# A two-phase delta-rule attention kernel: early first loads, another layout of the second phase's arrays, rounding first on GpSimd

## The edit

- The arrays of both phases are laid out in another order. `am` of the last iteration gets room of its own (the room of `kh` and `qh`, once their last readers are done); `tx` is split into two arrays.
- SyncE: the row stores of `mrow` come ahead of those of `xt` and `v` in every iteration. The loads of window 0 (`are`, `lb`, `kt`, `v`, `ad`) are issued within the last iteration; the block stores of the last two iterations come after the first two windows' loads.
- GpSimd: the rounding of a weight block stands first in the iteration, not behind `qd`; the clearing of `tx` is done in iterations 12 and 13, and the clearing of the state inside the first inverse.
- ScalarE, VectorE: the wait for all of the first phase's stores is put off (ScalarE) or dropped (VectorE).

```diff
-        def load_wide(w):
+        def load_lb(w):
             b = w % 2
             e.dma_start(out=s_lb[...], in_=d_be[w // 2, :, w % 2]).then_inc(*tick("lb%d" % b, w, 16))
+
+        def load_are(w):
...
+        def am_of(j):
+            return s_am15 if j == NPAIR - 1 else s_am[:]
...
         for i in range(NPAIR + 1):
-            if i == NPAIR:
-
-                for name in ("st_be", "st_kt", "st_qt", "st_a", "dc"):
-                    e.wait_ge(*at(name, NPAIR - 2))
-                e.wait_ge(*at("st_v", NPAIR - 1))
-                e.wait_ge(*at("ppf", (NPAIR - 1, "b1")))
-                load_wide(0)
-                load_v(0)
-                load_kt(0)
-                load_ad(0)
-                load_qt(0)
...
             if i < NPAIR:
-                e.wait_ge(*at("tb", (i, "x")))
-                e.dma_start(out=d_xt[i], ...)
-                e.wait_ge(*pp_at(i, "v0"))
-                e.wait_ge(*pp_at(i, "v1"))
-                e.dma_start(out=d_v[i], in_=s_v[:]).then_inc(*tick("st_v", i, 16))
-
                 e.wait_ge(*at("psp", i))
...
                                     ).then_inc(*tick("mrw", i, 16))
+                e.wait_ge(*at("tb", (i, "x")))
+                e.dma_start(out=d_xt[i], ...)
+                if i == NPAIR - 1:
+
+                    e.wait_ge(*at("dc", i - 2))
+                    e.wait_ge(*at("ppf", (i, "k1")))
+                    load_are(0)
+                e.wait_ge(*pp_at(i, "v0"))
+                e.wait_ge(*pp_at(i, "v1"))
+                e.dma_start(out=d_v[i], in_=s_v[:]).then_inc(*tick("st_v", i, 16))
+
+                if i == NPAIR - 1:
+
+                    e.wait_ge(*at("st_be", i - 2))
+                    e.wait_ge(*at("st_v", i - 1))
+                    e.wait_ge(*at("st_kt", i - 2))
+                    e.wait_ge(*at("st_a", i - 2))
+                    load_lb(0)
+                    load_kt(0)
+                    load_v(0)
+                    load_ad(0)
+            if i == NPAIR:
+                e.wait_ge(*at("ppf", (NPAIR - 1, "b1")))
+                e.wait_ge(*at("st_qt", NPAIR - 2))
+                load_qt(0)
+                load_lb(1)
+                load_are(1)
+                load_kt(1)
             if i > 0:
...
             if i == NPAIR:
-                load_wide(1)
                 load_ad(1)
-                load_kt(1)
+                load_v(1)
                 load_qt(1)
-                load_v(1)
-            if i == NPAIR - 1:
-                blocks(j)
...
-            if i > 0 and i != NPAIR - 1:
+            if 0 < i < NPAIR - 1:
                 blocks(j)
 
-        for name in ("st_v", "st_x", "st_k2", "st_kt", "st_qt", "st_be", "st_qk", "st_a"):
+        e.wait_ge(*at("st_v", NPAIR - 1))
+        e.wait_ge(*at("st_x", NPAIR - 1))
+        load_turned(0)
+        for name in ("st_be", "st_k2", "st_kt", "st_qt", "st_qk", "st_a"):
             e.wait_ge(*at(name, NPAIR - 1))
-        e.wait_ge(*at("ssq", (NPAIR - 1, 1)))
+        load_state(0)
+        load_x(0)
         for w2 in range(2):
...
-        load_turned(0)
-        load_state(0)
-        load_x(0)
         load_turned(1)
         load_state(1)
         load_x(1)
+        blocks(NPAIR - 2)
+        blocks(NPAIR - 1)
```

GpSimd, ScalarE and VectorE:

```diff
         for i in range(NPAIR):
+            if i - 1 in FW:
+                round_w(i - 1)
+            if i == FW[-1] + 3:
+                e.wait_ge(*at("tbf", (FW[-1], "f")))
+                e.memset(s_tx0[:], 0.0).then_inc(*tick("txz", 0))
+            if i == FW[-1] + 4:
+                e.memset(s_tx1[:], 0.0).then_inc(*tick("txz", 1))
             e.wait_ge(*pp_at(i, "k1"))
...
-            if i - 1 in FW:
-                round_w(i - 1)
             if i in FW:
...
-        e.wait_ge(*at("ppf", (NPAIR - 1, "b1")))
-        e.wait_ge(*at("ssq", (NPAIR - 1, 1)))
-        e.wait_ge(*at("st_x", NPAIR - 2))
-        e.memset(s_s[:, 0:512], 0.0).then_inc(*tick("zero", "all"))
-        e.memset(s_tx[:], 0.0).then_inc(*tick("txz", 0))
-        e.wait_ge(*at("txz", 0))
...
             d10 = own(e.tensor_tensor(tb(12, 2), zt, pr, ALU.add))
+            if w == 0:
+
+                e.wait_ge(*at("ppf", (NPAIR - 1, "b1")))
+                e.memset(s_s[:, 0:512], 0.0).then_inc(*tick("zero", "all"))
...
     # ScalarE, ahead of the second phase
-        for name in ("st_v", "st_x", "st_k2", "st_kt", "st_qt", "st_be", "st_qk", "st_a"):
-            e.wait_ge(*at(name, NPAIR - 1))
+        e.wait_ge(*at("st_x", NPAIR - 1))
+        e.wait_ge(*at("ppf", (NPAIR - 1, "b1")))
+        e.wait_ge(*at("ssq", (NPAIR - 1, 1)))
...
     # ScalarE, end of window 0
+                    if w == 0:
+
+                        for name in ("st_v", "st_k2", "st_kt", "st_qt", "st_be", "st_qk", "st_a"):
+                            e.wait_ge(*at(name, NPAIR - 1))
...
     # VectorE, masked(j, r)
             if r == 0:
                 e.wait_ge(*at("gex", (j, 1)))
-                if j > 0:
+                if j == NPAIR - 1:
+                    e.wait_ge(*at("tbf", (j, "q")))
+                    e.wait_ge(*at("k2", j))
+                    e.wait_ge(*at("qd", j))
+                elif j > 0:
                     e.wait_ge(*at("st_a", j - 1))
                     e.wait_ge(*at("dc", j - 1))
+                if j > 0:
                     e.wait_ge(*at("st_qk", j - 1))
...
     # VectorE, ahead of the second phase
-        for name in ("st_v", "st_x", "st_k2", "st_kt", "st_qt", "st_be", "st_qk", "st_a"):
-            e.wait_ge(*at(name, NPAIR - 1))
```

More of the change, by code:

```diff
@@ L176, in build_program @@
     s_w = {m: sbuf("w_" + m, (128, NP * D), BF16, ph0) for m in "kqvb"}
-    s_wa = sbuf("wa_", (128, NP * H), BF16, ph0)
     s_fw = sbuf("fw_", (128, D), F32, ph0)
@@ L195, in build_program @@
     s_pr = sbuf("pr_", (H, PT), F32, ph0)
-    s_kh = sbuf("kh_", (128, D), BF16, ph0)
-    s_qh = sbuf("qh_", (128, D), BF16, ph0)
     s_v = sbuf("v_", (128, D), BF16, ph0)
     s_be = sbuf("be_", (128, D), BF16, ph0)
+    s_fq = sbuf("fq_", (128, 96), F32, ph0)
+    s_wa = sbuf("wa_", (128, NP * H), BF16, ph0)
     s_bt = sbuf("bt_", (128, D), BF16, ph0)
@@ L207, in build_program @@
     s_gx = sbuf("gx_", (128, D), F32, ph0)
+    s_qm = sbuf("qm_", (128, D), F32, ph0)
     s_am = sbuf("am_", (128, D), F32, ph0)
-    s_qm = sbuf("qm_", (128, D), F32, ph0)
+    s_khq = sbuf("khq", (128, 2 * D), BF16, ph0)
     s_al = sbuf("al_", (H, 2 * PT), F32, ph0)
@@ L217, in build_program @@
     s_st = sbuf("st_", (128, 16), F32, ph0)
-    s_fq = sbuf("fq_", (128, 96), F32, ph0)
+    s_am15 = s_khq[:].bitcast(F32)
+    s_kh, s_qh = s_khq[:, 0:D], s_khq[:, D:2 * D]
     for t in reversed(ph0):
@@ L228, in build_program @@
     s_ad = sbuf("ad", (128, 2 * 512), F32, ph1)
[L229 to L236, removed]
     s_u = sbuf("u_", (128, 2 * 64), F32, ph1)
@@ L239, in build_program @@
     s_utc = sbuf("utc", (128, 2 * 128), F32, ph1)
+    s_lqt = sbuf("lqt", (128, 2 * 512), F32, ph1)
+    s_s = sbuf("s_", (128, 2 * 512), F32, ph1)
+    s_pd3 = sbuf("pd3", (128, 1792), F32, ph1)
     s_p2 = sbuf("p2_", (128, 256), F32, ph1)
+    s_tx0 = sbuf("tx0", (128, 3072), F32, ph1)
+    s_bb = sbuf("bb", (128, 256), F32, ph1)
+    s_zt = sbuf("zt", (128, 256), F32, ph1)
+    s_bd = sbuf("bd", (128, 4 * 2 * NP * 56), F32, ph1)
+    s_uh = sbuf("uh", (128, 2 * 512), F32, ph1)
+    s_utk = sbuf("utk", (128, 512), F32, ph1)
+    s_lt = sbuf("lt", (128, 2 * D), BF16, ph1)
     s_lk2 = sbuf("lk2", (128, 2 * 512), F32, ph1)
     s_lqk = sbuf("lqk", (128, 2 * 512), F32, ph1)
-    s_lt = sbuf("lt", (128, 2 * D), BF16, ph1)
     s_xr = sbuf("xr", (128, 2 * D), F32, ph1)
-    s_uh = sbuf("uh", (128, 2 * 512), F32, ph1)
-    s_utk = sbuf("utk", (128, 512), F32, ph1)
     s_sgm = sbuf("sgm", (128, 512), F32, ph1)
-    s_ct = sbuf("ct", (128, D), BF16, ph1)
+    s_lg = sbuf("lg", (128, D), BF16, ph1)
     s_ya = sbuf("ya", (128, D), F32, ph1)
-    s_lg = sbuf("lg", (128, D), BF16, ph1)
     s_yb = sbuf("yb", (128, D), F32, ph1)
@@ L255, in build_program @@
     s_cx = sbuf("cx", (128, D), BF16, ph1)
-    s_sm = sbuf("sm", (128, 224), F32, ph1)
+    s_ct = sbuf("ct", (128, D), BF16, ph1)
+    s_sm = sbuf("sm", (128, 288), F32, ph1)
+    s_tx1 = sbuf("tx1", (128, 3072), F32, ph1)
+    s_z = sbuf("z_", (128, 512), F32, ph1)
     for t in reversed(ph1):
@@ L260, in build_program @@
     s_gs = s_yb[:].bitcast(BF16)[:, 0:D]
+    s_tx = (s_tx0, s_tx1)
     pb = [psum("bank%d" % n, (128, 512)) for n in range(8)]
@@ L352, in load_wide @@
                         ).then_inc(*tick("lb%d" % b, w, 16))
+        def load_are(w):
+            b = w % 2
             for h2 in range(2):
@@ L424, in blocks @@
                     r0 = w2 * 64 + c * 8
-                    e.dma_start(out=dst, in_=s_am[r0:r0 + 8, :].rearrange(
+                    e.dma_start(out=dst, in_=am_of(j)[r0:r0 + 8, :].rearrange(
                         "s (h t) -> s h t", h=H)[:, :, c * 8:c * 8 + 8]).then_inc(*tick("dc", j, 16))
         for i in range(NPAIR + 1):
```

(48 more changed lines are left out.)

## What the kernel has to compute

```python
def attn(x):                                  # x: layernormed input, 16 heads of 64
    q, k, v, gate = (x @ W.T for W in (Wq, Wk, Wv, Wg))
    beta = sigmoid(x @ Wb.T)
    a = exp(-exp(A_log) * softplus(x @ Wa.T + dt_bias))
    q = q / norm(q) / 8; k = k / norm(k)
    for t in range(2048):                     # per head, S is 64x64
        S = S * a[t]
        S = S + outer(k[t], (v[t] - k[t] @ S) * beta[t])
        y[t] = q[t] @ S
    return (rmsnorm(y) * silu(gate)) @ Wo.T + bo
def ffn(x):                                   # blocks of 32 scaled and rounded to FP6 values
    return round_fp6(x) @ round_fp6(Wf).T + bias
x = x + layernorm(attn(layernorm(x)))
x = x + layernorm(ffn(layernorm(x)))
```

## Baseline

| | |
|---|---|
| median of 3 runs | 1531.63 us (1530.8 to 1532.32) |
| profiled execution, its own time | 1529.62 us |
| its span (slowest core) | 1528.1 us |
| spans of the 8 cores | 1510.9 to 1528.1 us |
| busy, PE / DVE / ACT / POOL | 72% / 60% / 56% / 62% |
| mean granted clock of that core | 0.874 |
| share of the chain that ended last: PE / DVE / ACT / SyncE's queue / POOL / issue | 33% / 24% / 12% / 10% / 5% / 11% |

### Profiler output for the unedited kernel

How to read it: one execution, slowest core, us unless ns; L and a number is a source line. 1 busy time by engine, 2 the same in 40 slices (tenths; PEclk the granted TensorE clock), 3 DMA queues, 4 the chain that set the end, 5 groups by cost and what they waited for, 6 DMA issues and landing times.

```text
span 1528.1 us, 32995 instructions; the slowest of 8 cores (1510.9 to 1528.1 us)
## 1 busy us (share of the span) xinstructions
PE 1102.6 (72%) x9872; PEld 569.1 (37%) x9872; DVE 913.4 (60%) x2404; ACT 851.8 (56%) x2355; POOL 948.0 (62%) x881
## 2 busy tenths in 40 slices
PE   0488778887888217788777777787778777777862
PEld 0144434443444204343343333443434334343420
DVE  1356576657555013546767776776776776777552
ACT  0165545555665215546767766766766676675532
POOL 7113533453313284567788898898898889889322
PEclk9799999999999555668999998988999999999666
DMA  9975544454453878555777777677586686765100
GB/s 155 181 187 155 178 146 138 137 177 133 143 175 119 193 182 161 123 111 142 157 166 161 162 181 158 137 186 165 131 196 154 159 177 163 163 152 136 36 27 28
DMA packets 196230, 226.51 MB, mean 148 GB/s; under 512 B 88115, under 2 KB 108883, under 8 KB 196058
## 3 DMA queue, kind: packets, MB, share of 16 engines
q1 hardware_dynamic: 188106, 211.78, 55.8%
q0 software_dynamic: 7952, 12.62, 5.4%
HBM read 168.46 MB, written 63.96 MB: 152 GB/s over the span
## 4 chain that ended last, share of the span: by engine, by line
PE 33%; DVE 24%; ACT 12%; issue 11%; SPq 10%; POOL 5%; DMA 4%; another core or an unknown queue 1%; DVEq 0%; POOLq 0%; ACTq 0%
PE bank L765 6%; PE bank L1036 6%; PE bank L944 6%; SPq L425 4%; DVE p_ L1641 3%; DVE p_ L1651 3%; DMA w_v<-Wv 3%; PE bank L907 3%; ACT sgm L1297 2%; PE bank L934 2%; DVE p_ L1645 2%; DVE bank L1647 2%; PE bank L967 2%; ACT utc L1265 2%; DVE sm L1659 2%
## 5 line engine op out<-in xcount | busy, mean ns | idle before, releaser
L1641 DVE TENSOR_TENSOR p_<-tx_,bank 128x128 f32<-128x128 f32 x256 | 71.8, 281 | 241.6 <-PE bank L944 168.0
L594 POOL TENSOR_TENSOR kd_<-kh_,gneg_ 128x1024 f32<-128x1024 bf16 x16 | 30.4, 1902 | 289.5 <-PE bank L791 175.8
L944 PE MATMUL bank<-bd,utc 64*64 64x64 f32 (+3 forms) x1280 | 141.0, 297 | 92.3 <-ACT utc L1265 50.9
L1289 ACT ACTIVATE bd<-ad,hm 128x96 f32<-128x96 f32 (+1 forms) x512 | 183.5, 419 | 25.4 <-DMA sqk<-qm_ 25.4
L693 POOL TENSOR_TENSOR pd<-are,tx_ 128x512 f32<-128x512 f32 (+2 forms) x96 | 155.3, 1618 | 0.0
L944 PEld LDWEIGHTS bank<-bd,utc 128*64 128x64 f32 (+1 forms) x1280 | 78.8, 151 | 200.2 <-issue 198.3
L1265 ACT COPY utc<-bank 64x128 f32<-64x128 f32 x224 | 58.0, 259 | 162.3 <-PE bank L934 161.9
L934 PE MATMUL bank<-idf,u_ 128*64 128x128 f32 x224 | 68.1, 304 | 99.2 <-DVE u_ L1654 86.0
L1275 ACT COPY u_<-bank 128x32 f32<-128x32 f32 x224 | 41.1, 184 | 136.4 <-DVE p_ L1651 133.0
L1036 PE MATMUL bank<-wo_,ct 128*128 128x512 bf16 x256 | 104.0, 474 | 1.5 <-ACT ct L1319 1.5
L699 POOL TENSOR_TENSOR tx_<-tx_,pd 128x256 f32<-128x256 f32 x96 | 92.2, 961 | 13.8
(11 more groups left out here) (197 smaller groups left out, 2951.1 us busy)
## 6 DMA issues: line engine op xcount, KB each, us to landing
are<-sdc SPq DMA_DIRECT2D x64, 1024.0 KB, 13.7
x_<-x SPq DMA_DIRECT2D x16, 512.0 KB, 6.2
sk<-k_ SPq DMA_DIRECT2D x32, 256.0 KB, 4.9
skt<-kt_ SPq DMA_DIRECT2D x16, 512.0 KB, 3.0
sqt<-qt_ SPq DMA_DIRECT2D x16, 512.0 KB, 3.6
sa<-am_ SPq DMA_DIRECT2D x16, 512.0 KB, 4.7
sqk<-qm_ SPq DMA_DIRECT2D x32, 256.0 KB, 5.0
lkt<-skt SPq DMA_DIRECT2D x32, 256.0 KB, 15.2
```

Of the source, the lines that this page charges most:

```text
L944: mm = e.matmul(r[h2 * 64:(h2 + 1) * 64, :, lo * 8:hi * 8], s_utc[0:k1, u0 + h2 * 64:u0 + (h2 + 1) * 64], bd[:, h2, :, (lo - 1) * 8:(hi - ...
L1289: block = e.activation(out=bd[:, :, hp], in_=ad, func=AF.Copy, scale=s_hm[:, hp:hp + 1])
L1641: first = e.tensor_tensor(p1, sq4(t3, 0), row4(r3[:, :, 0:4]), ALU.mult)
```

## Expected

It took VectorE's chain in the weight iterations and the handover between the phases to decide the time: 1531.6 - 30 - 25 = 1477 us, called 1480 for the queue's extra loads, range 1460 to 1506.

## Measured

Change in run time: -3.9%.

The changed kernel takes 1471.84 us (median of 4 runs, 1468.69 to 1483.6) against 1531.97 us; the ratio is 0.961, 95% interval 0.957 to 0.965, so about 60 us or 3.9%.

The account below looks back on a forecast made before the run.

Parts of the forecast that it names:

- The main cause: First phase, weight iterations: VectorE's 5.40 us wait for GpSimd's rounding goes when rounding comes first; about 30 us gained.
- 4 of the 5.4 us in each of 7 to 8 iterations: First phase: the part of VectorE's wait for the rounding counted as gained per weight iteration, giving about 30 us.
- 25.6 us that PE and the queue need: First phase: claimed floor for an iteration's length, taken from the iteration after the last weight block.
- The handover: Between the phases: earlier first loads, and lt ahead of all block stores, end VectorE's waits sooner; net 25 us.
- about 30 us earlier: Handover: inverse ending near 525 and lt in near 536 us, the claimed gain before the third window's delay.
- The delay of the third window: Handover: thirty-two block stores ahead of its loads, 14 to 28 us of issue, make its inverse some 5 us late.
- The way to end slower: Block stores delay the third window over 40 us and the rounding's wait only moves; near 1543 us, slower chance 0.05.

## Review

### Why the prediction was right, and which of its terms were off

The forecast was 1480 us (1460 to 1506) from 1531.6; measured were 1471.84 us. It had two causes, and both are what the kernel gained by. The first was sized too small; in the second two terms missed and cancelled, and that part of the fit is luck.

**The main cause: the rounding of the weight block on GpSimd.** The prediction said that VectorE's 5.40 us wait for it stands on the path of every weight iteration and goes when the rounding fills GpSimd's idle time. It does: the iterations fell from 30.46 to 25.39 us on the mean core. With that edit alone they fell to 25.89 us, the kernel took 1504.3 us against 1535.9 (ratio 0.979), and the mean core's span was 34.4 us less. Without it and with all else the wait was back at 5.40 us and the iteration at 30.5 us.

The mis-sized term is the step "4 of the 5.4 us in each of 7 to 8 iterations". Its reason was that the iteration can't become shorter than the 25.6 us that PE and the queue need; but 30.6 less 25.6 is 5.0 and not 4, and 5.1 were measured, 35.5 us in seven iterations. Nor are the 25.6 us a floor, as the iteration they come from still held the wait for the last rounding, on the same core:

```profile
373.98 1.23 DVE L1510 TENSOR_TENSOR fx_<-fv_,fq_ 128x1024 bf16<-128x1024 f32 x1 [5.40 <-POOL fv_ L587]
```

With the rounding first that iteration took 23.2 us. There the removed wait of 5.4 us gave only 2.4. In all the first phase gave 37.0 us instead of 30: with the rounding alone 32.9, and 4.1 more with the rest, which the prediction had not counted.

**The handover.** The prediction said that the first inverse would end near 525 and `lt` be in near 536 us, from this last `qd`, that is 30 and 41 us after it, and a net gain of 25 us.

```profile
494.63 1.90 POOL L607 TENSOR_TENSOR qd_<-qh_,ptx_ 128x1024 f32<-128x1024 bf16 x1
```

On the mean core the first solve follows the last `qd` after 32.4 us and the second chunk after 48.0 (50.4 and 70.3 before). So the inverse was sized well, and `lt` came 6 to 7 us late: it was issued at 40.3, and only 7.1 us later did PE's matmul that waits for it start. In place of "about 30 us earlier" the second chunk is 22 us earlier. The delay of the third window, put at 5 us, was 0.2 us on the mean core, and the window after it came 2.0 us sooner. These misses cancel: 24.1 us up to the start of window 3 instead of 25.

What ended the handover is the load of `lt`, in every kernel tried. On all 8 cores of all eight the second chunk starts 0.51 or 0.52 us after the matmul that waits for `lt`:

| mean of 8 cores, us | `lt` issued, after the last `qd` | from there to the matmul | second chunk, after the last `qd` |
|---|---|---|---|
| before | 65.9 | 3.8 | 70.3 |
| only the rounding moved | 66.0 | 3.7 | 70.3 |
| the changed kernel | 40.3 | 7.1 | 48.0 |
| without the move of the rounding | 39.8 | 7.3 | 47.6 |
| block stores put back ahead of `lt` | 55.6 | 3.2 | 59.3 |
| window 0's loads put back behind the last iteration | 46.2 | 7.3 | 54.0 |
| mrow stores put back behind `xt` and `v` | 37.1 | 7.2 | 44.9 |
| `lt` ahead of window 1's `ad` | 39.8 | 3.8 | 44.1 |

So the issue moved by 25.6 us, and 3.3 of these went into a longer way to the matmul. It is the long one in the four kernels that issue `lt` almost directly behind the eight loads of `ad` (10.5 us of issuing in the changed kernel), and short where the block stores stand between or `lt` goes first. That these loads still fill the DMA engines is likely and was not shown.

With the thirty-two block stores put back ahead of `lt` 13.2 of the 24.1 us were lost up to the start of window 3, and the kernel took 1485.98 us. With window 0's loads put back behind the last iteration 6.6 us were lost by the same mark, and they too are `lt`'s, which was issued 5.9 us later; the first solve came 11.2 us later, but still ahead of `lt`. If the pieces add up, some 4 us are left for the room of its own for the last `am` and the waits of ScalarE and VectorE put off; these were not undone alone.

**The way to end slower** needed the block stores to hold up the third window by over 40 us. They took 16.9 us to issue on the slowest core and not 28, and hold it up by little: window 2's loads are issued right behind them, and its inverse comes about when VectorE is ready for it. It shows when the wait ahead is shortened: with `lt` ahead of window 1's `ad` the first windows ran 3.9 us earlier, and VectorE gave it all back in waiting for window 2's inverse (29.4 to 34.0 us from window 1 to window 2).

**SyncE's order in the first phase** was no part of the forecast. With the mrow stores put back behind those of `xt` and `v` the first phase was 4.0 us longer, 26.2 to 26.6 us an iteration on half of the cores, but the handover 3.1 us shorter up to window 3, as `lt` was issued sooner after the last `qd`. The kernel took 1477.68 us, by ratio (0.9612) the same. Why only half of the cores need the order stays open.

The trace of the kernel with `lt` ahead of window 1's `ad` shows what a wait on the queue does to what stands behind it. SyncE issues nothing from 484.83 to 496.45 us, while it waits for the stores of `kt` and `qt`; `lt` follows at 496.45 and the loads of `ad`, ahead of which the changed kernel has no such wait, at 496.83. The Trainium skill (DMA: Bandwidth & Descriptors, "Anatomy of one DMA — SWDGE (gpsimd) path") says that DMA engines do not wait on semaphores, and that such a wait is made on the issuing sequencer, ahead of dispatch. The trace agrees. That unrelated stores cost the same by their mere issue is seen with the block stores ahead of `lt`: it was issued 58.7 us after the last `qd` on core 3 instead of 43.1.

### What to carry to other kernels

An operation that another engine waits for belongs ahead of those that nobody needs until the next iteration, wherever its own input is ready; look for an engine that is idle at the start of an iteration and releases someone at its end. Before you take an iteration of the same kernel as a bound, see whether the wait that you remove still stands in it, and work out what the bound leaves. Where phases meet, one queue's order sets the end: put there first the load that the busiest engine's next instruction in order needs, add to its issue the time until its reader starts, which was 3 or 7 us here by what stood just ahead, and expect that the loads behind small stores become the next wait.

### What the runs showed of the hardware

TensorE's granted clock fell after an idle stretch of PE, and that stretch went with the wait. Windows of before, core 1: one weight iteration and the one after the last block (columns: length; busy us and count of PE, PEld, DVE, ACT, POOL; granted clock; DMA share; GB/s).

```profile
332.23:362.79 30.56, 24.09 (x176) 12.29 (x170) 20.16 (x44) 15.97 (x31) 12.89 (x7) 0.94 0.42 133
362.79:388.39 25.60, 22.42 (x176) 11.89 (x170) 16.34 (x40) 15.97 (x31) 10.87 (x6) 1.00 0.50 158
```

And after, core 3, one weight iteration:

```profile
299.20:324.57 25.37, 22.21 (x171) 11.96 (x170) 20.71 (x43) 15.97 (x30) 13.78 (x9) 1.00 0.46 143
```

Within a weight iteration of before, the idle stretch of PE, what follows it, and the rest of the iteration:

```profile
318.43:321.77 3.34, 0.00 (x1) 0.03 (x1) 3.11 (x11) 1.48 (x4) 0.00 (x0) 1.00 0.15 11
321.77:325.80 4.03, 4.03 (x18) 1.49 (x18) 2.72 (x7) 1.33 (x3) 0.00 (x0) 0.58 0.49 128
325.80:332.23 6.43, 6.43 (x61) 3.79 (x60) 5.42 (x12) 2.71 (x6) 0.00 (x0) 1.00 0.24 89
```

PE does nothing for 3.34 us and the clock is still at its full 2.4 GHz; in the 4.03 us behind it the granted clock is 0.58 on average, that is at 1.2 GHz for most of them, and then full again. The iteration from 362.79 us has VectorE's 5.40 us wait as well, but not this idle stretch, and its clock stays at 1.00: what the clock followed is PE's idle time and not the wait. The matmuls of a weight iteration took 24.1 us before and 22.2 after, so 1.9 us of PE's own time came back in each. ScalarE reads what they make for `sq_`, and VectorE's wait for `sq_` fell by 1.4 us an iteration, so a part of the 5.1 us gained may be the clock's; the two were not tried apart.

Operations of GpSimd and VectorE that now run side by side lengthen each other. GpSimd after, core 3:

```profile
224.92 2.50 POOL L626 TENSOR_TENSOR k_<-khq,ptx_ 128x512 f32<-128x512 bf16 x2
227.39 2.88 POOL L633 TENSOR_TENSOR qd_<-khq,ptx_ 128x1024 f32<-128x1024 bf16 x1
```

VectorE at the same time:

```profile
226.76 1.75 DVE L1544 TENSOR_TENSOR fx_<-fv_,fq_ 128x1024 bf16<-128x1024 f32 x1
```

`fx` took 1.23 us before, where GpSimd was idle, and `qd` 1.90 us in the later iterations (2.35 in the weight iterations of before). `fx` is longer by 0.52 us, about the time until `k_` ended, and `qd` by 0.98 us, about the time until `fx` ended. The Trainium skill (SBUF — State Buffer, "SBUF: two separate sides") describes a port pair shared by the two engines as an exclusive lock that whoever starts first holds for its whole instruction, if VectorE has two inputs in SBUF, as `fx` has, and GpSimd reads SBUF. The trace agrees with it in these lengths. The cost is probably hidden here, as VectorE waits 1.00 us for ScalarE a little later and GpSimd's next operation waits for VectorE; no run took it away.
